# A graph network on one core: a shorter ring of gathered rows, bias sums moved between engines, two groups fetched row by row by SyncE

## The chip, the cores and the metric

One core of a Trainium2 chip runs the whole program as one launch. The metric is device time in microseconds, the median of several executions. The engines have queues of their own: PE (matrix products), DVE (vector work), ACT (scalar functions), POOL (GpSimd, which here issues the gathers) and SP (SyncE, which issues the other transfers). They meet in semaphores: an instruction waits until a count is reached, and work and transfers raise counts when they end.

## The reference

A graph of 3125 nodes with 128 features and 103125 directed edges, sorted by destination. The first layer is attention over the edges with a dense block behind it, the second a message layer with radial weights; each is added to its input and normalised.

```python
# first layer, per edge (src -> dst), 4 heads of 32
alpha = sum(q[dst] * k[src], -1) / sqrt(32)
a     = softmax of alpha over the edges of one dst
conv  = segment_sum(a * v[src], dst) + x @ Wskip.T + bskip
out2  = layer_norm(conv @ Wout.T + bout + x) * ln1_w + ln1_b
out4  = layer_norm(relu(out2 @ W1.T + b1) @ W2.T + b2 + out2) * ln2_w + ln2_b
x     = layernorm(x + out4)
# second layer, per edge, 32 channels of one scalar and one vector
xs, xv = s @ W_up0, v @ W_up1                  # per node
h   = silu(silu(emb(edge_weight) @ w0 + b0) @ w1 + b1)
w   = (h @ w2 + b2).reshape(-1, 4, 32)
m0, m1 = w0 * xs[src], w1 * xs[src] * Y1       # Y1: direction of the edge
m2, m3 = w2 * xv[src], w3 * dot(xv[src], Y1)
out = segment_sum of them over dst, @ W_out, / 16
x   = layernorm(x + out)
```

## The kernel before

The edges lie in 806 tiles of 128, and four tiles make a group (the code's quad): 202 groups, NQ, of which the last has two real tiles. Both layers are a pass over the groups. Around them stand a set-up (to about 64 us), a dense stage on 8 chunks of nodes (about 1545 to 1642 us), and a last sum and normalisation (from 2980 us).

*Set-up.* PE makes k, v and q of all nodes, DVE adds their biases, and SP stores them to tables in DRAM: `kv_tab` (L354) and `q_tab` (L360). For each edge the distance of its destination from the first of its tile is needed along the free axis: SP loads `dst_rows` and `first_rows` as arrays of 101 partitions with 8 tiles in each (L356, L357), DVE subtracts them (L970), SP stores the difference as `rel_far` (L363).

*Pass one.* POOL gathers the k and v rows of each tile by an indirect DMA (L472), one instruction for a tile, into a ring of RING = 20 groups. Group q waits for `msg_ready`, that is until DVE has weighed group q - RING (L1043). Group 4 waits first for `q_out`, which here counts the `q_tab` and the `rel_far` stores. SP brings, for each group, the destinations' distances to all partitions (`rel`, L371) and four windows of 128 q rows at a start that is read from memory (`qwin`, L376: a load of four numbers, then for each window a register operation, a move and the DMA). ACT makes one-hot matrices of the distances, PE multiplies them with the windows (L524), DVE multiplies with k (L1024), sums to scores (L1034), and, a batch of 8 groups later, when the batch's softmax chain has run, weighs v (L1043). PE sums the messages by destination (L533), DVE adds them to `acc` (L1060). The order of each engine's work is written out by hand, in slots of one group: `product`, `scores`, `weigh`, `add_tile` and steps of the chain.

At the end of pass one SP loads the node features twice into ring slots that are free (`xc` at L427 when 186 groups are weighed, `xb` at L431 when 190 are) and four rows of biases and factors (L429); POOL adds the output bias to the one (L478) and the second norm's bias to the other (L480), and raises `xb_ready`. The dense stage waits for one and for two of these.

*Pass two.* The dense stage ends with `up_tab` (L436), the rows that the edges fetch. POOL has cleared `acc` when the chunks have used it (L482), waits until `up_tab` is stored, and gathers its rows (L490) into a ring of the same 20 groups; group q waits for `g_used`, that is until DVE has done L1341 of group q - RING. SP loads the radial inputs of two groups n at a time (L445, two DMAs), each pair waiting until the pair two before has been used. PE makes the weights of the two groups (L679, L685, L693, L696), DVE the messages (L1327 to L1348), PE sums them by destination (L707), and DVE adds them to `acc` (L1312).

```python
for q in range(NQ):                                   # POOL, pass two
    if q >= RING:
        pool.wait_ge(g_used, q - RING + 1)
    for k in real_tiles(q): ...                       # L490
for n in range(NQ // 2):                              # SP, pass two
    if n >= 2:
        sp.wait_ge(h1_mm, n - 1)
    for half in range(2): ...                         # L445
```

Of the kernel before, what the change touches and what calls it, by code (L numbers as in the profile page):

```python
# [14 lines left out]
P = 128  # L15
F32 = mybir.dt.float32
BF16 = mybir.dt.bfloat16
# [10 lines left out]
QT = 4  # L28
# [8 lines left out]
RING = 20  # L37
# [17 lines left out]
RP, RT = 101, 8  # L55
BIG = 1e38
assert NQ % 2 == 0 and H * BT == P and NT * P >= E and RP * RT == NT and 4 * NT <= NW
# [63 lines left out]
WEIGH_SLOTS = weigh_slots()  # L121

# [8 lines left out]
SKIPS = [*range(20, 34, 2)]  # L131

# [9 lines left out]
def build(nc, a, out):  # L142
    with ExitStack() as ctx:
# [61 lines left out]
        centring = sb("centring", [P, P])  # L205
        b2rep = sb("b2rep", [P, QT, D], BF16)
# [9 lines left out]
        def wt(off, n=P):  # L216
# [14 lines left out]
        dst_rows = yvec[0:RP, 0:RT * P].bitcast(I32)  # L231
        first_rows = yvec[0:RP, RT * P:RT * P + RT].bitcast(I32)
        rel_rows = yvec[0:RP, RT * P + 2 * RT:RT * P + 2 * RT + RT * P // 2].bitcast(BF16)
# [11 lines left out]
        xc, xb = [rowsf[:, k * 2 * QC:k * 2 * QC + TABLE_TILES * P].rearrange("p (t f) -> p t f", f=D) for k in (2, 6)]  # L245
        skipT = xT[:]
        wskip = wqkv[:, 0:D]
# [3 lines left out]
        row_l2w, row_l2b, row_b2, row_bout = [qwin[:, 3, k, :] for k in range(4)]  # L251
# [23 lines left out]
            sem("rel_ready"), sem("r_ready"), sem("r_out"), sem("emb_sq"), sem("emb_ready"), sem("pad_ready"))  # L275
        yprep, bprep, b2_in, const_ready, rows_ready = sem("yprep"), sem("bprep"), sem("b2_in"), sem("const_ready"), sem("rows_ready")
# [48 lines left out]

        def tile_cols(t):
            return slice(t * P, (t + 1) * P)
# [12 lines left out]
        def _(sp):  # L340
# [22 lines left out]
            sp.dma_start(rel_far.rearrange("(p n) -> p n", p=RP), rel_rows).then_inc(q_out, 16)  # L363
            sp.wait_ge(q_out, 16 * (len(fours) + 1))
# [36 lines left out]
            for q in range(NQ):  # L401
# [24 lines left out]
            sp.wait_ge(msg_ready, 186)  # L426
            sp.dma_start(xc.rearrange("p t f -> p (t f)"), a["x_rows"]).then_inc(ld_x[0], 16)  # L427
            sp.wait_ge(qe_ready, 200)
            sp.dma_start(qwin[:, 3].rearrange("p t f -> p (t f)"), a["row_vecs"].partition_broadcast(P)).then_inc(ld["dense"], 16)  # L429
            sp.wait_ge(msg_ready, 190)  # L430
            sp.dma_start(xb.rearrange("p t f -> p (t f)"), a["x_rows"]).then_inc(ld_x[1], 16)  # L431

# [5 lines left out]


            for n in range(NQ // 2):  # L440
# [20 lines left out]
        def _(pool):  # L461
# [475 lines left out]
        def _(dve):  # L937
# [32 lines left out]
            v.tensor_tensor(rel_rows.rearrange("p (t e) -> p t e", t=RT), dst_rows.rearrange("p (t e) -> p t e", t=RT),  # L970
# [524 lines left out]
```

## Time and profile before

| | |
|---|---|
| median of 3 runs | 3011.64 us (3006.81 to 3016.55) |
| profiled execution | 3012.77 us, span 3011.0 us, 37412 instructions |
| busy: PE, DVE, ACT, POOL | 1861.5, 1669.3, 1266.9, 1582.2 us |
| gathers, pass one (L472) | 806, 951 ns each; idle before them 687.9 us |
| gathers, pass two (L490) | 806, 988 ns each; idle before them 490.8 us |
| mean granted TensorE clock | 0.727 of full speed |

The span runs from the first to the last instruction; the execution's own time is 1.8 us longer. "Busy" counts the time in which an engine executes; issuing a transfer is not busy time for SP, and for POOL the gather instruction counts while it is processed, not until its rows land. An idle time has a releaser, the event that ended it; "issue" stands where the profile shows no event that was waited for, and "remote" where it found none on this core. The clock is that which TensorE was granted, as a share of 2.4 GHz.

### The profile page before, as it was taken

To read this page: it belongs to the slowest core of one execution; us is meant where nothing else is said; L and a number is where in the kernel's file an instruction comes from. 1 tells how busy PE (TensorE), PEld (TensorE's weight loads), DVE (VectorE), ACT (ScalarE), POOL (GpSimd) and SP (SyncE) were. 2 spreads that over 40 slices of the span, in tenths; PEclk is the share of its full clock that TensorE was granted. 3 is DMA by queue.
4 is the path that set the end of the run, shared out by engine and by line. 5 is a ranking of instruction groups with operands and counts; after the bars stand their busy time and mean duration, and the time that the engine had idled before them with its cause. 6 is when DMAs were issued, how large, how long until landed. Compare 5 with 4: busy or idle time off the path is not lost. (4 is left out here: it accounts for less than half of the span.)

```text
span 3011.0 us, 37412 instructions
## 1 busy us (share of the span) xinstructions
PE 1861.5 (62%) x9756; PEld 1447.4 (48%) x9756; DVE 1669.3 (55%) x4939; ACT 1266.9 (42%) x3058; POOL 1582.2 (53%) x1619
## 2 busy tenths in 40 slices
PE   2146445455455555455658147888877778888888
PEld 2144344354444444444545135555555555655566
DVE  2165455455455455455865036565665665566678
ACT  0045545355444455444645023333333343343345
POOL 3625555555555555555202756666666566666630
PEclk7556666666666666656678568888888887888899
DMA  5445554455554455544401211111111111111110
GB/s 184 142 115 139 136 146 134 135 141 144 142 147 130 136 141 147 143 129 136 134 2 32 53 38 45 45 45 46 45 45 45 42 45 44 45 46 45 45 28 23
DMA packets 242818, 271.29 MB, mean 90 GB/s; under 512 B 46292, under 2 KB 201898, under 8 KB 242094
## 3 DMA queue, kind: packets, MB, share of 16 engines
q0 software_dynamic: 64480, 158.57, 19.3%
q1 hardware_dynamic: 178126, 110.33, 13.3%
q8 instruction: 80, 1.31, 0.2%
q14 instruction: 132, 1.08, 0.1%
HBM read 256.57 MB, written 12.15 MB: 89 GB/s over the span
## 5 line engine op out<-in xcount | busy, mean ns | idle before, releaser
L472 POOL DMA_INDIRECT rows<-kv_tab,src_col x806 | 766.3, 951 | 687.9 <-DVE msg L1043 416.9
L490 POOL DMA_INDIRECT rows<-up_tab,src_col x806 | 796.2, 988 | 490.8 <-DVE rows L1341 236.9
L707 PE MATMUL ps<-hotT,rows 128*128 128x128 f32 x3232 | 512.9, 325 | 317.0 <-issue 207.5
L707 PEld LDWEIGHTS ps<-hotT,rows 128*128 128x128 f32 x3232 | 487.4, 235 | 368.8 <-issue 224.7
L524 PE MATMUL ps<-qwin,hotT 128*128 128x128 f32 x1616 | 358.5, 386 | 433.4 <-issue 181.8
L524 PEld LDWEIGHTS ps<-qwin,hotT 128*128 128x128 f32 x1616 | 321.5, 290 | 461.8 <-issue 358.6
L1312 DVE TENSOR_TENSOR acc<-acc,ps 128x256 f32 x808 | 336.4, 416 | 351.5 <-remote 171.5
L1060 DVE TENSOR_TENSOR acc<-acc,ps 128x128 f32 x808 | 227.7, 282 | 414.0 <-remote 326.5
L533 PE MATMUL ps<-hots,msg 128*128 128x128 f32 x1616 | 331.5, 371 | 49.3 <-DVE msg L1043 29.0
L533 PEld LDWEIGHTS ps<-hots,msg 128*128 128x128 f32 x1616 | 292.3, 272 | 80.3 <-DVE msg L1043 49.5
L758 ACT ACTIVATE hotT<-rel,consts 128x512 f32<-128x512 bf16 x202 | 144.5, 715 | 435.6 <-DMA qwin<-q_tab 273.2
L743 ACT ACTIVATE hots<-consts,nrel 128x128 f32<-128x128 f32 x808 | 255.5, 386 | 3.9 <-PE ps L533 3.9
L743 ACT ACTIVATE hotT<-consts,nrel 128x128 f32<-128x128 f32 x808 | 255.7, 390 | 2.7 <-PE ps L707 2.7
L906 ACT ACTIVATE rows<-ps,vecs 128x512 f32<-128x512 f32 x101 | 69.4, 688 | 437.8 <-remote 183.3
L696 PE MATMUL ps<-weights,rows 128*128 128x256 f32 x808 | 249.5, 435 | 0.0
L900 ACT ACTIVATE rows<-ps,vecs 128x512 f32<-128x512 f32 x101 | 69.5, 688 | 390.6 <-remote 157.9
L696 PEld LDWEIGHTS ps<-weights,rows 128*128 128x128 f32 x808 | 148.2, 204 | 114.0 <-issue 100.7
L1024 DVE TENSOR_TENSOR work<-ps,rows 128x512 f32<-128x512 f32 x202 | 137.9, 683 | 91.7 <-remote 67.0
L1329 DVE TENSOR_TENSOR rows<-ps,rows 128x128 f32<-128x128 f32 x202 | 58.0, 287 | 204.3 <-remote 137.8
L1034 DVE TENSOR_REDUCE alpha<-work 128x16 f32<-128x512 f32 x202 | 137.4, 680 | 0.3
L1043 DVE TENSOR_TENSOR msg<-rows,ps 128x512 f32<-128x512 f32 x202 | 136.4, 677 | 0.0
L679 PE MATMUL ps<-rows,weights 16*128 16x512 f32 x202 | 134.1, 748 | 2.9 <-DMA rows<-emb_rows 2.9
(168 smaller groups left out, 2218.0 us busy)
## 6 DMA issues: line engine op xcount, KB each, us to landing
qwin<-q_tab SPq DMA_DIRECT2D x808, 64.0 KB
rel<-rel_far SPq DMA_DIRECT2D x202, 128.0 KB
rows<-kv_tab,src_col POOLq DMA_INDIRECT x806
rows<-up_tab,src_col POOLq DMA_INDIRECT x806
rows<-emb_rows SPq DMA_DIRECT2D x202, 16.0 KB
weights<-r_far SPq DMA_DIRECT2D x25, 128.0 KB
emb_rows<-weights SPq DMA_DIRECT2D x25, 128.0 KB
rows<-in_x_rows SPq DMA_DIRECT2D x2, 1600.0 KB, 6.6
```

Of the source, the lines that this page charges most:

```text
L472: nc.gpsimd.indirect_dma_start(kvr[:, q % RING, k, :], None, kv_tab, bass.IndirectOffsetOnAxis(src_col[:, t:t + 1].bitcast(U32), 0)).then_ ...
L490: nc.gpsimd.indirect_dma_start(upr[:, q % RING, k, :], None, up_tab, bass.IndirectOffsetOnAxis(src_col[:, t:t + 1].bitcast(U32), 0)).then_ ...
L524: mm = pe.matmul(ps[:, 1 + q % 2, k * P:(k + 1) * P], hotT[:, q % TURNS, k, :], qwin[:, q % 4, k, :], start=True, stop=True)
L533: mm = pe.matmul(ps[:, 4 + j % SUMS, k * P:(k + 1) * P], msg0[:, j % 3, k, :], hot_of[:, j % HOTS, k, :], start=True, stop=True)
L696: mm = pe.matmul(to[:, k], h2s[:, u, (2 * half + k) * P:(2 * half + k + 1) * P], wt(W_M2, 2 * P).rearrange("p (s f) -> p s f", s=2), start ...
L707: mm = pe.matmul(ps[:, 4 + 2 * (q % 2) + k // 2, (2 * (k % 2) + m) * P:(2 * (k % 2) + m + 1) * P], left[:, q % 2, k, :], hot2[:, q % 2, k, ...
L743: op = nc.scalar.activation(to[:, k, :], iota, ACT.Square, bias=nrel[:, q * QT + k:q * QT + k + 1])
L758: nc.scalar.activation(to, rel[:, q % RELS, :], ACT.Square, bias=consts[:, K_NEGP:K_NEGP + 1]).then_inc(squareT_ready, 1)
L1024: v.tensor_tensor(work[:, q % 2, :].rearrange("p (t f) -> p t f", t=QT), ps[:, 1 + q % 2, :].rearrange("p (t f) -> p t f", t=QT), kvr[:, q ...
L1034: v.tensor_reduce(to, work[:, q % 2, :].rearrange("p (t h c) -> p t h c", t=QT, h=H), AX.X, ALU.add).then_inc(score_ready, 1)
L1060: v.tensor_tensor(to, to, ps[:, 4 + j % SUMS, k * P:(k + 1) * P], ALU.add).then_inc(acc_step, 1)
L1312: v.tensor_tensor(to, to, ps[:, 4 + 2 * (q % 2) + k // 2, (k % 2) * 256:(k % 2) * 256 + 256] .rearrange("p (m f) -> p m f", m=2), ALU.add) ...
```

## The change

- RING goes from 20 to 16 groups, for both passes.
- `dst_rows` and `first_rows` become arrays of 128 partitions by 808, the second written out for each edge (404 KB instead of 3.2 KB), and `rel_far` is stored from 128 partitions. Its store has a semaphore of its own, `rel_out`; POOL no longer waits for it at group 4, SP does before its first window.
- The node features are loaded during pass one, the rows of biases behind window 14, `xc` behind window 18 to a part of `acc`, `xb` behind window 26 to a buffer of its own. DVE adds the biases in 14 pieces, one at every second slot from 36 to 62 (XROWS). POOL's two adds are gone. `xb_ready` counts to 7 and 14 instead of 1 and 2, and POOL's clearing of `acc` waits for `u1_sb`, too.
- Groups 110 and 199 (SOLO) are not gathered in pass two. SP loads their 1024 row numbers, and behind the loads of radial inputs of n = 3 to 88 it fetches 8 or 16 rows in turn, one DMA of 512 bytes for a row, to the space of `xb`. DVE reads these two groups there, behind semaphores of their own.

```diff
-RING = 20
+RING = 16
+SOLO = (110, 199)
+ROW_CHUNK = 8
+XROWS = [*range(36, 64, 2)]
...
-            sp.dma_start(rel_far.rearrange("(p n) -> p n", p=RP), rel_rows).then_inc(q_out, 16)
-            sp.wait_ge(q_out, 16 * (len(fours) + 1))
+            sp.dma_start(rel_far.rearrange("(p n) -> p n", p=P), rel_rows).then_inc(rel_out, 16)
+            sp.wait_ge(q_out, 16 * len(fours))
+            sp.wait_ge(rel_out, 16)
...
+                if q == 14:
+                    sp.dma_start(row_vecs[:].rearrange("p k f -> p (k f)"), a["row_vecs"].partition_broadcast(P)).then_inc(ld["dense"], 16)
+                if q == 18:
+                    sp.wait_ge(yprep, 12)
+                    sp.dma_start(xc.rearrange("p t f -> p (t f)"), a["x_rows"]).then_inc(ld_x[0], 16)
+                if q == 26:
+                    sp.dma_start(xb[:].rearrange("p t f -> p (t f)"), a["x_rows"]).then_inc(ld_x[1], 16)
...
+            for b in range(2):
+                sp.wait_ge(up_out[b], 16 * len(range(b, NCH, 2)))
+            sp.wait_ge(z_ready, NCH)
+            sp.dma_start(row_numbers, a["solo_src"]).then_inc(ld["src"], 16)
+
+            def fetch_rows(c):
+
+                i, first = divmod(c * ROW_CHUNK, QC)
+                if c == 0:
+                    sp.wait_ge(ld["src"], 32)
+                _, numbers = nc.values_load_multi_w_load_instructions(
+                    row_numbers[0:1, c * ROW_CHUNK:(c + 1) * ROW_CHUNK], engines=(ET.SP,), min_val=0, max_val=N - 1,
+                    skip_runtime_bounds_check_because="sources are node numbers")
+                for r in range(ROW_CHUNK):
+                    k, e = divmod(first + r, P)
+                    sp.dma_start(solo[e:e + 1, i, k, :], up_tab[bass.ds(numbers[r], 1), :]).then_inc(solo_in[i], 16)
...
+                for c in range(max(0, 3 * (n - 3) // 2), min(len(SOLO) * QC // ROW_CHUNK, max(0, 3 * (n - 2) // 2))):
+                    fetch_rows(c)
...
                 if q == 4:
-                    pool.wait_ge(q_out, 16 * (len(fours) + 1))
+                    pool.wait_ge(q_out, 16 * len(fours))
...
-            pool.wait_ge(ld["dense"], 16)
-            pool.wait_ge(ld_x[0], 32)
-            nc.gpsimd.tensor_tensor(xc, xc, row_bout.unsqueeze(1).to_broadcast([P, TABLE_TILES, D]), ALU.add).then_inc(xb_ready, 1)
-            pool.wait_ge(ld_x[1], 32)
-            nc.gpsimd.tensor_tensor(xb, xb, row_l2b.unsqueeze(1).to_broadcast([P, TABLE_TILES, D]), ALU.add).then_inc(xb_ready, 1)
             pool.wait_ge(conv, NCH)
+            pool.wait_ge(u1_sb, NCH)
             nc.gpsimd.memset(acc[:], 0.0).then_inc(acc2_zero, 1)
...
             for q in range(NQ):
+                if q in SOLO:
+                    continue
                 if q >= RING:
                     pool.wait_ge(g_used, q - RING + 1)
...
+            def biased_rows(i):
+                to, row = (xc, row_bout) if i < len(fours) else (xb, row_l2b)
+                ts = slice(fours[i % len(fours)][0], min(fours[i % len(fours)][-1] + 1, TABLE_TILES))
+                dve.wait_ge(ld["dense"], 16)
+                dve.wait_ge(ld_x[i // len(fours)], 32)
+                v.tensor_tensor(to[:, ts, :], to[:, ts, :], row.unsqueeze(1).to_broadcast([P, ts.stop - ts.start, D]), ALU.add).then_inc(xb_ready, 1)
...
+                if q in XROWS:
+                    biased_rows(XROWS.index(q))
...
+                if q in SOLO:
+                    g = solo[:, SOLO.index(q)]
+                    dve.wait_ge(solo_in[SOLO.index(q)], 16 * QC)
+                else:
+                    g = upr[:, q % RING]
+                    dve.wait_ge(rows_in[q % RING], rows2_to(q))
```

On SP, from the last window of pass one to the first loads of pass two, before the change (`rows` is the ring, `qwin` holds the window rows and then the rows of biases, `emb_rows` the radial inputs):

```order
L382 DMA ends<-in_tile_ends 1x528
L427 DMA rows<-in_x_rows 128x3200
L429 DMA qwin<-in_row_vecs 128x512
L431 DMA rows<-in_x_rows 128x3200
L436 DMA up_tab<-exb 128x128
L436 DMA up_tab<-exb 128x4x128 x5
L436 DMA up_tab<-exb 128x3x128
L436 DMA up_tab<-exb 128x128
L445 DMA rows<-emb_rows 8x2x256 x202
```

The same place after the change (`xb` now holds the rows of the two groups, and an ISA row is the register operation of a fetched row):

```order
L392 DMA ends<-in_tile_ends 1x528
L446 DMA up_tab<-exb 128x128
L446 DMA up_tab<-exb 128x4x128 x5
L446 DMA up_tab<-exb 128x3x128
L446 DMA up_tab<-exb 128x128
L453 DMA qwin<-in_solo_src 1x1024
L472 DMA rows<-emb_rows 8x2x256 x8
L460 TENSOR_LOAD qwin
L465 ISA
L465 DMA xb<-up_tab 1x128
L465 ISA
L465 DMA xb<-up_tab 1x128
```

The three loads at the end of pass one are gone from here, a load of row numbers stands ahead of the first radial inputs, and from the fourth pair (n = 3) on fetched rows stand behind each pair, eight to a TENSOR_LOAD. The whole queue of SP grows from 2160 to 4423 rows.

On POOL, from its start to the first gathers that wait for a freed slot, before:

```order
L472 DMA rows<-kv_tab,src_col 128x256 [waits kv_out4,kv_out3,kv_out5,kv_out2,kv_out6,kv_out1,kv_out7,kv_out0,ld_src]
L472 DMA rows<-kv_tab,src_col 128x256 x15
L472 DMA rows<-kv_tab,src_col 128x256 [waits q_out]
L472 DMA rows<-kv_tab,src_col 128x256 x63
L472 DMA rows<-kv_tab,src_col 128x256 [waits msg_ready]
```

And after:

```order
L501 DMA rows<-kv_tab,src_col 128x256 [waits kv_out4,kv_out3,kv_out5,kv_out2,kv_out6,kv_out1,kv_out7,kv_out0,ld_src]
L501 DMA rows<-kv_tab,src_col 128x256 x15
L501 DMA rows<-kv_tab,src_col 128x256 [waits q_out]
L501 DMA rows<-kv_tab,src_col 128x256 x47
L501 DMA rows<-kv_tab,src_col 128x256 [waits msg_ready]
```

Sixteen gathers fewer stand between the wait for `q_out`, which no longer counts `rel_far`, and the first wait for DVE.

## Rows read from the trace of the kernel before

**Rows 1.** The page: busy us (share of the span) and instructions.
```profile
PE 1861.5 (62%) x9756; PEld 1447.4 (48%) x9756; DVE 1669.3 (55%) x4939; ACT 1266.9 (42%) x3058; POOL 1582.2 (53%) x1619
```

**Rows 2.** Busy time by stage, columns in the first line.
```profile
core 0: us, PE busy (x) PEld busy (x) DVE busy (x) ACT busy (x) POOL busy (x), PEclk, DMA share, GB/s
64.00:144.00 80.00, 11.95 (x48) 10.44 (x48) 8.36 (x9) 9.39 (x13) 60.09 (x64) 0.52 0.55 159
192.00:1454.00 1262.00, 647.75 (x3951) 569.41 (x3951) 673.12 (x1872) 620.81 (x1509) 689.42 (x726) 0.65 0.51 140
1642.00:1758.00 116.00, 33.66 (x87) 18.44 (x87) 11.12 (x33) 11.68 (x27) 87.21 (x92) 0.53 0.20 53
2902.00:2980.00 78.00, 76.65 (x425) 54.86 (x424) 71.92 (x227) 46.08 (x114) 0.26 (x1) 0.98 0.02 4
```

**Rows 3.** The chain of waits from 1640 us: start, length, what.
```profile
1663.63 14.09 issue
1679.70 16.94 issue
1697.13 21.91 issue
1720.35 21.10 issue
```

**Rows 4.** Timeline of SyncE's queue, q_tab rows: start, length, line, count.
```profile
99.78 14.70 SPq L376 DMA_DIRECT2D qwin<-q_tab  x4
703.06 3.76 SPq L376 DMA_DIRECT2D qwin<-q_tab  x4
1459.50 1.88 SPq L376 DMA_DIRECT2D qwin<-q_tab  x4
```

**Rows 5.** Timeline of POOL, pass one; idle before, releaser in brackets.
```profile
26.97 1.09 POOL L472 DMA_INDIRECT rows<-kv_tab,src_col  x1 [26.52 <-issue]
28.37 0.95 POOL L472 DMA_INDIRECT rows<-kv_tab,src_col  x1 [0.31 <-issue]
63.39 0.95 POOL L472 DMA_INDIRECT rows<-kv_tab,src_col  x1 [16.53 <-DMA rel_far<-yvec]
191.81 0.95 POOL L472 DMA_INDIRECT rows<-kv_tab,src_col  x1 [48.50 <-DVE msg L1043]
```

**Rows 6.** Two DVE lines by stage: ns min, median, max; first, last start.
```profile
L1024 DVE TENSOR_TENSOR work<-ps,rows x182: 672/684/692, 191.5 to 1452.5; 128x512 f32<-128x512 f32 x182
L1024 DVE TENSOR_TENSOR work<-ps,rows x8: 672/684/686, 1457.3 to 1498.9; 128x512 f32<-128x512 f32 x8
L1327 DVE TENSOR_TENSOR rows<-rows,yvec x177: 545/552/618, 1786.3 to 2900.9; 128x384 f32<-128x384 f32 x177
L1327 DVE TENSOR_TENSOR rows<-rows,yvec x19: 550/552/553, 2907.0 to 2980.1; 128x384 f32<-128x384 f32 x19
```

**Rows 7.** Timeline of SyncE's queue at the start.
```profile
29.21 22.30 SPq L360 DMA_DIRECT2D q_tab<-rows  x7
```

**Rows 8.** Timeline of DVE in the set-up and behind the first stream.
```profile
48.54 1.23 DVE L970 TENSOR_TENSOR yvec<-yvec 101x1024 bf16<-101x1024 int32 x1 [19.93 <-DMA yvec<-in_first_rows]
151.63 0.69 DVE L1024 TENSOR_TENSOR work<-ps,rows 128x512 f32<-128x512 f32 x1 [19.59 <-remote]
```

**Rows 9.** DMA issues by line: count, KB each, median us to landing.
```profile
acc<-in_r_col SPq DMA_DIRECT2D x1, 404.0 KB, 8.7
rows<-in_x_rows SPq DMA_DIRECT2D x2, 1600.0 KB, 6.6
```

**Rows 10.** Timeline of DVE at the end of pass one.
```profile
1479.06 0.41 DVE L1111 TENSOR_TENSOR_SCAN fw<-same,scr 128x128 f32<-128x128 f32 x1
1479.39 7.09 DVE L1112 TENSOR_TENSOR_SCAN bw<-same,scr 128x128 f32<-128x128 f32 x1
1503.30 0.28 DVE L1060 TENSOR_TENSOR acc<-acc,ps 128x128 f32 x1
1503.50 5.46 DVE L1071 TENSOR_TENSOR same<-dst_lanes 128x129 f32<-128x129 int32 x1
```

**Rows 11.** Timeline of POOL, end of pass one and start of pass two.
```profile
1479.22 6.99 POOL L478 TENSOR_TENSOR rows<-rows,qwin 128x3200 f32<-128x3200 f32 x1 [24.59 <-DMA qwin<-in_row_vecs]
1501.87 6.94 POOL L480 TENSOR_TENSOR rows<-rows,qwin 128x3200 f32<-128x3200 f32 x1 [15.66 <-DMA rows<-in_x_rows]
1642.62 0.97 POOL L490 DMA_INDIRECT rows<-up_tab,src_col  x1 [27.33 <-DMA up_tab<-exb]
```

**Rows 12.** SyncE's emb_rows loads over the span: ns min/median/max.
```profile
L445 SPq DMA_DIRECT2D rows<-emb_rows x202: 263/276/973, 1640.7 to 2951.0; - x101
```

More of the change, by code:

```diff
@@ L54 @@
 HS = BT + 1
-RP, RT = 101, 8
 BIG = 1e38
-assert NQ % 2 == 0 and H * BT == P and NT * P >= E and RP * RT == NT and 4 * NT <= NW
+assert NQ % 2 == 0 and H * BT == P and NT * P >= E and 4 * NT <= NW
 assert all(0 < e - s <= BQ for s, e in zip(STARTS, STOPS)) and QT * (NQ - 1) < REAL
@@ L205, in build @@
         centring = sb("centring", [P, P])
+        xb = sb("xb", [P, TABLE_TILES, D])
+        row_vecs = sb("row_vecs", [P, 4, D])
         b2rep = sb("b2rep", [P, QT, D], BF16)
@@ L230, in build @@
         hotf = rowsf[:, RING * QC:RING * QC + 16 * QC]
-        dst_rows = yvec[0:RP, 0:RT * P].bitcast(I32)
-        first_rows = yvec[0:RP, RT * P:RT * P + RT].bitcast(I32)
-        rel_rows = yvec[0:RP, RT * P + 2 * RT:RT * P + 2 * RT + RT * P // 2].bitcast(BF16)
+        dst_rows, first_rows = [yvec[:, k * NT:(k + 1) * NT].bitcast(I32) for k in range(2)]
+        rel_rows = yvec[:, 2 * NT:2 * NT + NT // 2].bitcast(BF16)
         kvr = rowsf.rearrange("p (s t f) -> p s t f", s=RING, t=QT)
@@ L244, in build @@
         zT = hotf[:, 14 * QC:15 * QC]
-        xc, xb = [rowsf[:, k * 2 * QC:k * 2 * QC + TABLE_TILES * P].rearrange("p (t f) -> p t f", f=D) for k in (2, 6)]
+        xc = acc[:, 0, 0:TABLE_TILES * P].rearrange("p (t f) -> p t f", f=D)
         skipT = xT[:]
+        solo = xb[:].rearrange("p t f -> p (t f)")[:, 0:len(SOLO) * QC].rearrange("p (s t f) -> p s t f", s=len(SOLO), t=QT)
+        row_numbers = qwin[0:1, 0:2].rearrange("p b t f -> p (b t f)").bitcast(I32)
         wskip = wqkv[:, 0:D]
@@ L250, in build @@
         wup = qwin[:, 2, 0, :]
-        row_l2w, row_l2b, row_b2, row_bout = [qwin[:, 3, k, :] for k in range(4)]
+        row_l2w, row_l2b, row_b2, row_bout = [row_vecs[:, k, :] for k in range(4)]
         bst = fw[:, 0:CT * 6].rearrange("p (t s) -> p t s", s=6)
@@ L324, in gathers_to, with rows2_to @@
             return 16 * sum(len(real_tiles(i)) for i in range(q % RING, q + 1, RING))
+        def rows2_to(q):
+            return gathers_to(NQ - 1 - (NQ - 1 - q % RING) % RING) + 16 * sum(len(real_tiles(i)) for i in range(q % RING, q + 1, RING) if i not in SOLO)
         def tile_cols(t):
@@ L425, in _ @@
             batch_rows(BATCHES - 1)
[L426 to L431, printed above, removed]
             for j in range(NCH):
@@ L969, in _ @@
             dve.wait_ge(ld["graph"], 64)
-            v.tensor_tensor(rel_rows.rearrange("p (t e) -> p t e", t=RT), dst_rows.rearrange("p (t e) -> p t e", t=RT),
-                            first_rows.unsqueeze(2).to_broadcast([RP, RT, P]), ALU.subtract).then_inc(rel_ready, 1)
+            v.tensor_tensor(rel_rows, dst_rows, first_rows, ALU.subtract).then_inc(rel_ready, 1)
             dve.wait_ge(ld["const"], 16)
@@ L1252, in third_input @@
                 dve.wait_ge(za_ready, j + 1)
-                dve.wait_ge(xb_ready, 2)
+                dve.wait_ge(xb_ready, 2 * len(fours))
                 dve.wait_ge(conv, j + 1)
@@ L1275, in _ @@
             attended(1)
-            dve.wait_ge(xb_ready, 1)
+            dve.wait_ge(xb_ready, len(fours))
             first_sum(0)
@@ L1387 @@
     "consts": (P, K_N), "vecs": (P, V_N), "weights": (P, W_N), "wqkv": (P, 3 * D), "bqkv": (3 * D,), "xT": (P, NW),
-    "src_col": (P, NT), "dst_col": (P, NT), "dst_first": (NT,), "dst_rows": (RP, RT * P), "first_rows": (RP, RT), "dst_lanes": (BATCHES * P, P + 2),
+    "src_col": (P, NT), "dst_col": (P, NT), "dst_first": (NT,), "dst_rows": (P, NT), "first_rows": (P, NT), "dst_lanes": (BATCHES * P, P + 2),
     "tile_ends": (BATCHES, 4 * H * HS), "r_col": (P, NT), "attr_col": (P, 3 * NT), "mlp_b2": (1, D),
-    "x_rows": (P, TABLE_TILES * P), "row_vecs": (4 * D,),
+    "solo_src": (1, len(SOLO) * QC), "x_rows": (P, TABLE_TILES * P), "row_vecs": (4 * D,),
 }
@@ L1451, in layout @@
     a["src_col"] = src.reshape(NT, P).T
+    a["solo_src"] = np.concatenate([src[q * QC:(q + 1) * QC] for q in SOLO]).reshape(1, -1)
     tiles = dst[1:-1].reshape(NT, P)
@@ L1454, in layout @@
     a["dst_first"] = tiles[:, 0]
-    a["dst_rows"] = tiles.reshape(RP, RT * P)
-    a["first_rows"] = tiles[:, 0].reshape(RP, RT)
+    a["dst_rows"] = tiles.reshape(P, NT)
+    a["first_rows"] = np.repeat(tiles[:, 0], P).reshape(P, NT)
     around = np.empty((BATCHES, H, BT, P + 2), np.int32)
```

7 lines of the change are left out of this document (3 added, 4 removed).

## The prediction

> **What bounds the kernel now.** I read the page's busy shares first [rows 1]. No engine is full: PE 62%, DVE 55%, POOL 53%. So the share says little, and the next view is busy time by stage [rows 2]. It shows two kinds of stretch. Where POOL gathers without a pause (64 to 144 us, 1642 to 1758 us), PE and DVE are busy for 12 and 8 of 80 us, and for 34 and 11 of 116 us: almost nothing is computed. Where POOL has ended (2902 to 2980 us), PE is busy for 76.65 of 78 us. The steady stretches lie between.
>
> The third view is the chain of waits at the start of pass two [rows 3]: it runs through DVE, with holes of 14 to 22 us put down to "issue", that is, to nothing the profile names. SyncE shows the same from its side: four q_tab rows take 1.88 us to issue when POOL has ended, 14.70 us deep in the first stream, and 3.76 us in the steady part of pass one [rows 4]. I read this as one effect: some microseconds into an unbroken run of gathers every other engine gets its instructions slowly, until POOL pauses. A gather is 0.95 us [rows 5], and 64 of them fill the 80 us [rows 2]: 1.25 us each, 5.0 us for a group of four tiles.
>
> The fourth view gives the pace, as starts of one DVE line [rows 6]. Pass one: (1452.5 - 191.5)/181 = 6.97 us a group; without gathers (1498.9 - 1457.3)/7 = 5.94, of which one stretched instruction (D below) is 6.7/7, so 4.98. Pass two: (2900.9 - 1786.3)/176 = 6.33 us with gathers, (2980.1 - 2907.0)/18 = 4.06 without. A group computed without gathers beside it is thus 2.0 us cheaper in pass one and 2.3 us in pass two, and the two opening streams, in which POOL fills the ring, are the dearest places of the program.
>
> **The change part by part**, in time order. The sum is made against the profiled execution, 3012.77 us (span 3011.0, 1.8 us around it), 1.1 us above the median 3011.64.
>
> *A. Start and ring of pass one: -29.* Before, POOL gathers 16 tiles from 26.97 us, waits 16.53 us for rel_far, and from 63.39 us fills the other 16 groups, 64 gathers, to 143.3 us; then it waits 48.50 us for the first freed slot [rows 2, 5]. The first wait is there because dst_rows and first_rows, with 101 partitions, hold SyncE's queue (22.30 us for seven q_tab issues behind them) and reach DVE at 48.5 us [rows 7, 8]; an array of the same 404 KB with 128 partitions lands in 8.7 us [rows 9], and POOL no longer waits for rel_far at all. So the stream now runs through from 26.97 us for 64 gathers, 64 x 1.25 = 80.2, to 107.2 us: 36.1 us earlier. Against that, product 4 stood at 151.6 us, 8 us behind the stream's end, and the eight up to 191.5 us took (191.5 - 151.6)/8 = 5.0 us each [rows 6, 8]; now I expect one or two fewer 8 us behind the stream's end, 1.4 x 5.0 = 7: 36 - 7 = 29. Bounds: no product lost, -36; the set-up squeezed behind the stream (4 products), -15.
>
> *B. End of pass one: +8.* With 16 slots four groups fewer are left when POOL ends: 4 x (6.97 - 4.98).
>
> *C. Bias and loads put into pass one: +8.* Fourteen DVE pieces, twelve at 0.68 us (the 128x512 of the line in rows 6) and two at 0.28 us (128x128 [rows 10]), are 8.7 us. DVE is busy for 673 of 1262 us there [rows 2], so its gaps can cover some; the cover is not sure, as a piece may stand where the batch's chain waits: I take 5 (0 to 9). The two x_rows loads, 6.6 us each on an idle machine [rows 9], now lie among the gathers and can hold up windows: 0 to 13, I take 3, as SyncE's windows run ahead by three groups.
>
> *D. POOL's two adds go: -12.* While they run, 6.99 and 6.94 us [rows 11], one DVE scan takes 7.09 us where the like one before it takes 0.41, and one compare takes 5.46 us where a 128x128 operation takes 0.28 [rows 10]: 6.7 + 5.2 = 11.9. DVE has no gap there, so this is on the path. What is late next is DVE itself. The memset, now also behind u1_sb, has the 27.33 us that POOL waited before pass two's first gather [rows 11] and costs nothing; without that cover it would cost its own length.
>
> *E. Opening stream of pass two: -13.* Before, it is 92 gathers, 115 us from 1642.62 [rows 2, 11]: 20 groups of ring and three freed meanwhile. With 16 it is 76, 16 x 1.25 = 20 us shorter. About one group less is computed in it (holes of 14 to 22 us [rows 3], one to a group), to be made up at 4.1 to 6.3 us: -15. SyncE's added wait for up_tab and the load of 1024 row numbers stand ahead of the first emb_rows load, which PE waits for: 0 to +4, I take +2.
>
> *F. End of pass two: +9.* Four groups fewer behind POOL's last gather: 4 x (6.33 - 4.06).
>
> *G. Two groups without gathers: -4.5.* 2 x (6.33 - 4.06). DVE's waits for them come late enough: the rows are spread over n = 3 to 88, the first group's last row goes out near n = 45, its use is at n = 55.
>
> *H. SyncE's 1024 one-row fetches: +10.* Behind each pair of emb_rows loads stand 12 rows on average, and the next pair is queued behind them; PE waits for that, and DVE for PE. A row of pass one (a register operation, a move and a DMA) costs 1.88/4 = 0.47 us free, 3.76/4 = 0.94 us in the steady part, 14.70/4 = 3.7 us deep in a stream [rows 4]. An emb_rows DMA is 0.28 us [rows 12]; a load of row numbers I put at one row. Twelve rows, 1.5 such loads and two emb_rows loads: 6.9 us free, 13.2 us at 0.94, against two groups' 12.66 us. So at the steady price it just does not fit, at the free one it fits twice, and emb_rows is asked for two pairs ahead. Bounds: 0 and +60 (13.2 and a little more, 0.7 us on each of 86 pairs). I take +10, nearer the free row than the steady one, as a late pair holds up consumption, POOL then waits for its slots and SyncE runs free again.
>
> Sum: -29 + 8 + 8 - 12 - 13 + 9 - 4.5 + 10 = -23.5; 3012.8 - 23.5 = 2989.3. I forecast 2989 us.
>
> The trace puts a group at 6.33 us with gathers against 4.06 without [rows 6], with PE, which shares nothing with POOL that the profile names, slowed like the rest [rows 2]. The Trainium skill (SBUF — State Buffer, Who interferes with whom) speaks against a reading by which gathers as such hold up computing: DMA never contends with a compute engine, PE and ACT never wait on anyone, and only DVE and GpSimd share a port pair. By that rule the length of a stream would cost nothing by itself, much as in the second rival below. PE's 12 busy microseconds of 80 do not bear it out.
>
> **The rivals.**
> *SyncE becomes the bound of pass two (slower).* If SyncE is choked for longer than I think, a pair takes over 12.66 us. POOL streams 10.0 us for two groups; were 8 us of these choked at 3.7 us a row, 2.2 rows would go out in them, and the other 9.8, with 1.3 us of loads, take 5.9 us: 13.9 us, +1.25 on each of 86 pairs, +107; with the other terms (without H) 3012.8 - 33.5 + 107 = 3086. It decides from about 6.7 us choked in a pair. For it: the row at 14.70 us, and the 13.2 us above. Against it: the steady part's streams are short, and POOL's waiting gives SyncE its pace back. Half of it ends near 3030. The Trainium skill (DMA: Bandwidth & Descriptors, Rules for kernel authors) points this way: many small transfers are to be coalesced, as under 64 KB one pays mostly overhead; a fetched row is 512 B.
>
> *The ring is neutral.* The choking could be a cost per gather and not per unbroken run: then the same gathers cost the same wherever they lie, A shrinks to the 16.5 us that POOL waits for rel_far, and B, E's -15 and F vanish: -16.5 + 8 - 12 + 2 - 4.5 + 10 = -13, 3000 us. For it: the steady stretch loses 2.3 us a group in short streams too. Against: DVE's 11 of 116 us in the long stream is far worse than its 673 of 1262 us.
>
> *The start gains little.* If the set-up that used POOL's pause before 63 us is now choked as a whole, A is -15, and with C at its upper end (22) the sum is -23.5 + 14 + 14 = +4.5: 3017, no change.
>
> **How the numbers follow.** Forecast with its terms inside their bounds 0.55 (own range 2965 to 3003), ring neutral 0.17 (2990 to 3010), start gains little 0.10 (3000 to 3020), SyncE the bound 0.18 (3010 to 3100, its middle form likelier than the full one). A measurement of this kernel can't tell 0.3%, 9 us, from no change: 3002.6 to 3020.7 is the same. Faster: 0.54 + 0.11 + 0.02 = 0.67; same: 0.01 + 0.06 + 0.08 + 0.03 = 0.18; slower: 0.15, all of the first rival. The range for 8 in 10 leaves out a fifth, most of it on the first rival's side: 2958 to 3032.
>
> **What would show it.** A: POOL's wait of 16.53 us gone, the first stream's end near 107 us, POOL's next gather near 162 us instead of 191.81. D: no DVE scan above 1 us near the end of pass one. E: the stream from pass two's start ends some 95 us after it began, not 115. F: 13 to 15 groups on DVE behind POOL's last gather, where 18 were. H: PE waits for emb_rows at most a few times; a pace above 6.33 us between groups 6 and 176, and less behind 176, would make the first rival right. If pass one's stream ends at 107 us and POOL's next gather comes after 180 us, term A is wrong; if the stream of pass two is shorter and its first ten groups are not earlier, E is.

## The result

The changed kernel is slower: 3055.84 us (median of 6, 3049.16 to 3058.84) against 3012.18 us (median of 6), a ratio of 1.0139 with a 95% interval of 1.0122 to 1.0156. I had forecast 2989 us and a range up to 3032. The profiled execution took 3051.48 us, its span is 3049.7 us.

The page of the changed kernel first: busy time, and of the groups of instructions POOL's gathers in pass two and PE's sums, which answer to L490 and L707 of before. The columns are count, busy us, mean ns, idle us before and its main releaser.

```profile
PE 1888.9 (62%) x9756; PEld 1477.5 (48%) x9756; DVE 1667.2 (55%) x4953; ACT 1267.2 (42%) x3058; POOL 1549.7 (51%) x1609
...
L517 POOL DMA_INDIRECT rows<-up_tab,src_col x798 | 776.4, 973 | 585.4 <-DVE rows L1380 347.4
L734 PE MATMUL ps<-hotT,rows 128*128 128x128 f32 x3232 | 553.1, 342 | 348.4 <-DVE rows L1387 302.1
```

Beside [rows 1] the shares have hardly moved. POOL gathers less and waits 95 us more (490.8 before), mostly for DVE; PE needs 342 ns for a sum instead of 325. Neither says where it happened. For that I set the starts of the same DVE instructions of both traces side by side, and the forecast's sum up to the same point:

| start of | before | after | moved | forecast up to here |
|---|---|---|---|---|
| product of group 12, pass one | 191.5 | 159.0 | -32.4 | A: -29 |
| product of group 180 | 1358.2 | 1334.4 | -23.9 | A and C: -21 |
| first message, pass two | 1649.4 | 1628.0 | -21.4 | A to D: -25 |
| message of group 6 | 1786.3 | 1748.0 | -38.3 | A to E: -38 |
| message of group 180 | 2890.5 | 2924.6 | +34.1 | with G, H: -32.5 |
| message of group 201 | 2980.1 | 3020.1 | +40.0 | with F: -23.5 |

Up to group 6 of pass two the sum holds, if not each of its terms. Between groups 6 and 180, exactly where SyncE fetches rows, 72 us are lost that were to be 5.5.

The start, on POOL's timeline of the changed kernel (start, length, idle time before with its releaser); the rows answer to [rows 5] and the last of [rows 11]:

```profile
27.32 1.08 POOL L501 DMA_INDIRECT rows<-kv_tab,src_col  x1 [26.86 <-issue]
107.07 0.95 POOL L501 DMA_INDIRECT rows<-kv_tab,src_col  x1 [0.30 <-issue]
159.39 0.95 POOL L501 DMA_INDIRECT rows<-kv_tab,src_col  x1 [51.37 <-DVE msg L1076]
...
1621.60 0.95 POOL L517 DMA_INDIRECT rows<-up_tab,src_col  x1 [22.50 <-DMA up_tab<-exb]
1711.14 0.94 POOL L517 DMA_INDIRECT rows<-up_tab,src_col  x1 [0.30 <-issue]
1718.90 0.95 POOL L517 DMA_INDIRECT rows<-up_tab,src_col  x1 [6.82 <-DVE rows L1380]
```

No wait for rel_far any more; the first stream ends at 108 us, and the next gather follows at 159.39 us instead of 191.81. In pass two the opening stream is 90 us long instead of 115.

The steady part of pass two: the DVE line that answers to L1327, groups 6 to 182 (group 110 in the second row, as its rows lie in `xb`; columns as in [rows 6]), and the groups behind the last fetch. Below, at the end of pass one, the scan that answers to the stretched one of [rows 10], and the products behind POOL's last gather there.

```profile
L1366 DVE TENSOR_TENSOR rows<-rows,yvec x176: 549/552/609, 1748.0 to 2934.7; 128x384 f32<-128x384 f32 x176
L1366 DVE TENSOR_TENSOR rows<-xb,yvec x1: 551/551/551, 2452.7 to 2452.7; 128x384 f32<-128x384 f32 x1
...
L1366 DVE TENSOR_TENSOR rows<-rows,yvec x11: 551/552/609, 2875.3 to 2934.7; 128x384 f32<-128x384 f32 x11
...
L1145 DVE TENSOR_TENSOR_SCAN bw<-same,scr x2: 386/386/387, 1467.9 to 1501.1; 128x128 f32<-128x128 f32 x2
L1057 DVE TENSOR_TENSOR work<-ps,rows x5: 672/684/684, 1458.1 to 1483.0; 128x512 f32<-128x512 f32 x5
```

(2934.7 - 1748.0)/176 = 6.74 us a group, where [rows 6] give 6.33; behind the last fetch (2934.7 - 2875.3)/10 = 5.9 us. The scan's longest is 387 ns where it was 7.09 us.

Is SyncE late with the radial inputs, as term H and the first rival had it? Its own lines in pass two, who waited for them, and a stretch of its timeline:

```profile
L472 SPq DMA_DIRECT2D rows<-emb_rows x202: 264/288/579, 1621.2 to 2991.0; - x101
  PE ps L706: 4.4, 1
```

```profile
2207.89 0.63 SPq L472 DMA_DIRECT2D rows<-emb_rows  x2
2209.50 13.23 SPq L465 DMA_DIRECT2D xb<-up_tab  x16
2222.78 0.63 SPq L472 DMA_DIRECT2D rows<-emb_rows  x2
2224.41 4.88 SPq L465 DMA_DIRECT2D xb<-up_tab  x8
2235.29 0.63 SPq L472 DMA_DIRECT2D rows<-emb_rows  x2
```

It is not. PE waits for radial inputs once, 4.4 us, at the very start, as before (2.9). From the issue of a pair's second load to PE's first use of the pair I find 19.1 us at least and 23.6 us at the median over n = 5 to 87 (before: 18.9 and 22.4). SyncE is full with 16 rows (13.23 us and straight on to the next pair) and idle for 6 us behind 8; it keeps up. Yet the others are slower. What it costs them was the question for the experiments.

### The profile page after: what moved, and what is told of

Its sections match the earlier page's. It is cut to its first block and busy times, and to the rows that moved or that the text cites. A ratio compares the mean times of both kernels' runs of the same rounds, so it can differ in the third digit from the quotient of the medians.

```text
span 3049.7 us, 40631 instructions
## 1 busy us (share of the span) xinstructions
PE 1888.9 (62%) x9756; PEld 1477.5 (48%) x9756; DVE 1667.2 (55%) x4953; ACT 1267.2 (42%) x3058; POOL 1549.7 (51%) x1609
## 5 line engine op out<-in xcount | busy, mean ns | idle before, releaser
L517 POOL DMA_INDIRECT rows<-up_tab,src_col x798 | 776.4, 973 | 585.4 <-DVE rows L1380 347.4
L734 PE MATMUL ps<-hotT,rows 128*128 128x128 f32 x3232 | 553.1, 342 | 348.4 <-DVE rows L1387 302.1
L734 PEld LDWEIGHTS ps<-hotT,rows 128*128 128x128 f32 x3232 | 523.2, 251 | 395.6 <-DVE rows L1387 339.9
L723 PE MATMUL ps<-weights,rows 128*128 128x256 f32 x808 | 230.3, 408 | 0.0
L723 PEld LDWEIGHTS ps<-weights,rows 128*128 128x128 f32 x808 | 137.8, 190 | 98.9 <-issue 88.1
L712 PE MATMUL ps<-rows,weights 128*128 128x512 f32 x202 | 154.4, 861 | 3.5 <-ACT rows L927 3.5
```

The source lines that it names most:

```text
L517: nc.gpsimd.indirect_dma_start(upr[:, q % RING, k, :], None, up_tab, bass.IndirectOffsetOnAxis(src_col[:, t:t + 1].bitcast(U32), 0)).then_ ...
L712: pe.matmul(ps[:, 1, :], wt(W_M1), h1s[:, n % 2, :], start=True, stop=True).then_inc(h2_mm, 1)
L723: mm = pe.matmul(to[:, k], h2s[:, u, (2 * half + k) * P:(2 * half + k + 1) * P], wt(W_M2, 2 * P).rearrange("p (s f) -> p s f", s=2), start ...
L734: mm = pe.matmul(ps[:, 4 + 2 * (q % 2) + k // 2, (2 * (k % 2) + m) * P:(2 * (k % 2) + m + 1) * P], left[:, q % 2, k, :], hot2[:, q % 2, k, ...
```

## The experiments

The runs were made in four rounds, and the kernel before did not take the same time in each: 3020 us in the first, 3064 in the second, 3020 and 3015 in the later ones. So I compare ratios to the kernel before of the same round, and traces for the pace.

### Without the fetches

POOL gathers groups 110 and 199 as well, SyncE fetches nothing; all else of the change stays.

```diff
-                for c in range(max(0, 3 * (n - 3) // 2), ...):
-                    fetch_rows(c)
...
-                if q in SOLO:
-                    continue
```

> The changed kernel without SyncE's row fetches: all 202 groups are gathered by POOL; ring of 16, 128-partition loads, DVE's bias pieces and the load of row numbers stay. Measured so far: before 3012, changed 3056; in the changed kernel's trace groups 6 to 180 of pass two take 6.76 us each, before 6.35, which is +72 us, while everything up to group 6 is 38 us earlier. Theory F (the fetches cost it): the pace goes back to about 6.35 us, time 3056 - 72 = 2984 us (2975 to 2995), below the kernel before by some 28 us. Theory R (a ring of 16 makes the steady part of pass two slower by itself): the pace stays near 6.75, time 3045 to 3060.

Measured: 0.9919 (0.9890 to 0.9948), 2992.67 us against 3020.23. Theory F. Between the 1.0139 of the changed kernel and this lie 0.022, some 66 us. Theory R, that the ring of 16 slows the steady part, falls: the pace is 6.36 us. A second time, beside later runs:

> The changed kernel without fetches once more, on the chip of the two runs behind it: 0.992 of before, or less on a chip where before is slower.

0.9904 (0.9876 to 0.9933). The rest of the change is thus a gain of 0.8 to 1%, 24 to 29 us, where the sum without G and H has 29.

### Fetches that nothing uses

As the changed kernel, but POOL gathers the two groups, too, and DVE reads those.

```diff
-                if q in SOLO:
-                    continue
...
-                    g = solo[:, SOLO.index(q)]
+                g = upr[:, q % RING]
```

> The changed kernel with the fetches kept and used by nothing: POOL gathers groups 110 and 199 as well. What two groups without gathers are worth: by my term G 4.5 us, so 3060 us; if POOL paces pass two by its own stream, two groups of 5 us, 3066. If leaving the two groups out is what upsets the ring (theory R2: the ring's slots are then freed out of step), it falls to about 2985.

1.0164 (1.0136 to 1.0193); later 1.0135 (1.0114 to 1.0155):

> The full fetches used by nothing, again, as the upper end on this chip: 1.016 of before, 24 thousandths over the run without fetches.

Leaving the two groups out is worth 0.0025 or nothing that can be told (my term G of 4.5 us is 0.0015), so it isn't that which upsets the ring. The fetches themselves cost 0.0245 over the run without, 74 us of 3020.

### What in a fetch is dear

A fetch is, for 8 rows, one load of row numbers and, for each row, a register operation, a move and a DMA whose address is in a register. Four kernels on the base of the one without fetches, with gathers for all groups and nothing using the rows: fixed addresses (1024 DMAs, no loads, no register work), loads kept but seven rows of eight at fixed addresses, numbers loaded once (a move and a DMA for each row), and no transfers at all but 6400 waits on a semaphore that has been reached, which stand in the trace as 3114 instructions.

```diff
# fixed addresses
+                    sp.dma_start(solo[e:e + 1, i, k, :], up_tab[first + r:first + r + 1, :]).then_inc(solo_in[i], 16)
# loads kept
+                    row = up_tab[bass.ds(numbers[r], 1), :] if r == 0 else up_tab[first + r:first + r + 1, :]
# numbers loaded once
+                if c == 0:
+                    fetched.extend(nc.values_load_multi_w_load_instructions(row_numbers[0:1, 0:ROW_CHUNK], ...)[1])
# waits alone, behind each pair of loads
+                    for _ in range(2 * (3 * ROW_CHUNK + 1)):
+                        sp.wait_ge(ld["src"], 32)
```

> As the run with fetches used by nothing, but the 1024 one-row DMAs have fixed addresses: one instruction for a row instead of three, and no loads of row numbers; 1024 instructions instead of 3200, the same transfers. Theory T (the cost is with the transfers): as that run, 3056 to 3066. Theory I (the cost is with SyncE's instructions, whatever they do): a third of the 75 us, 3005 to 3015. Theory L (SyncE comes late with the radial inputs): SyncE is then done in a third of the time and nothing is left, 2984.

> As the run without fetches, but at the places of the fetches SyncE carries out 3200 instructions that move nothing, waits on a semaphore that has long been reached. Theory I: as with fetches, 3050 to 3065. Theory T: as without them, 2984.

> As the run with fetches used by nothing (1.0164 of before), but the row numbers are loaded and turned into addresses once: the 1024 DMAs take their addresses from registers, with one move before each, and fetch the same eight rows over and over. 2048 instructions instead of 3200, and no further loads of numbers. Fixed addresses cost 18 us, 3200 waits 30 us, the fetches 74 us over the run without any. If it is a count (9 ns for an instruction, 9 more for a transfer): 28 us, 1.001 of before. If it is addresses from registers: near the full 74 us, 1.016. If it is the loads of numbers and the register operations: near the 18 us of fixed addresses, 0.998.

The first gave 0.9978 (0.9955 to 1.0002), 3011 us, the second 1.0018 (1.0002 to 1.0033), 3022 us: 18 and 30 us over the run without fetches of their round. Theory T has both wrong (3056 to 3066, and 2984 us): instructions that move nothing cost, and as many transfers with fixed addresses cost a quarter of what the fetches do. Theory I has the first right (3005 to 3015) and the second too dear (3050 to 3065): it is not a mere count of instructions. The third gave 1.0060 (1.0041 to 1.0078), in the round in which the kernel before is slower, which left its place open. So it ran again with the ends and the missing fourth in one round:

> Fetches used by nothing, all 128 loads of row numbers kept, but of eight rows only the first takes its address from a register; the other seven have fixed addresses. If the loads of numbers are what is dear beside the transfers: near the full fetches, 1.012 to 1.016 of before where those give 1.016. If the addresses from registers are: near the fixed addresses with an eighth of the difference, 1.000 where those give 0.998.

> Addresses from registers, numbers loaded once, again, now beside the other two on one chip. If addresses from registers are dear: 1.010 to 1.016, over the run with loads. If the cost goes by the count of instructions alone (2048 of 3200, with 18 us for the transfers): 1.002.

> Fixed addresses, again, as the lower end on this chip: 0.998 of before, 6 thousandths over the run without fetches.

Measured: fixed addresses 0.9969 (0.9944 to 0.9994), loads kept 1.0046 (1.0022 to 1.0070), numbers loaded once 1.0064 (1.0036 to 1.0093), the full fetches 1.0135. I had set loads and addresses against each other; both carry a part, 0.008 and 0.010 above fixed addresses, and together they make the 0.017 of the full fetch. None is the culprit.

The traces order them. Busy time in the same 900 us of pass two (1850 to 2750 us) for, in this order: the kernel before, without fetches, fixed addresses (the later run), waits alone, numbers loaded once and loads kept (the later runs), full fetches (the later run), the changed kernel. Columns as in [rows 2]: PE, PEld, DVE, ACT, POOL, then the clock.

```profile
1850.00:2750.00 900.00, 726.32 (x3276) 510.56 (x3274) 551.15 (x1704) 352.65 (x853) 564.54 (x570) 0.83 0.17 45
```

```profile
1850.00:2750.00 900.00, 712.55 (x3250) 503.95 (x3251) 549.55 (x1697) 350.68 (x849) 558.83 (x566) 0.85 0.16 45
```

```profile
1850.00:2750.00 900.00, 711.79 (x3191) 510.44 (x3190) 538.87 (x1662) 343.96 (x829) 548.10 (x553) 0.82 0.16 44
```

```profile
1850.00:2750.00 900.00, 715.23 (x3179) 506.39 (x3179) 536.65 (x1658) 342.29 (x828) 542.38 (x553) 0.81 0.16 44
```

```profile
1850.00:2750.00 900.00, 696.32 (x3105) 496.08 (x3103) 527.15 (x1623) 334.41 (x810) 532.16 (x542) 0.82 0.16 43
```

```profile
1850.00:2750.00 900.00, 697.48 (x3118) 499.32 (x3117) 530.12 (x1633) 337.41 (x816) 534.26 (x542) 0.82 0.16 43
```

```profile
1850.00:2750.00 900.00, 715.01 (x3030) 505.29 (x3029) 512.71 (x1582) 327.12 (x788) 511.99 (x527) 0.75 0.15 42
```

```profile
1850.00:2750.00 900.00, 701.63 (x3044) 503.89 (x3043) 514.89 (x1589) 327.95 (x793) 510.44 (x525) 0.76 0.16 42
```

Read POOL's count, the gathers in 900 us: 570, 566, 553, 553, 542, 542, 527, 525. I added up the lengths of SyncE's own instructions in that window: 41, 41, 258, 272, 298, 334, 425 and 432 us. The order is the same: the longer SyncE is at work beside the gathers, the slower everyone is, whether it moves data or only waits on something that is there. It is not proportional (13 gathers for the first 217 us, 26 for the next 167). Fixed addresses and waits keep it at work for much the same time (258 and 272 us) and leave the same 553 gathers, so no run shows that a transfer costs more than the instruction that issues it.

Read also the clock: 0.75 with full fetches, 0.85 without. PE is busy for 715.01/(527/4) = 5.43 us a group there, without fetches for 712.55/(566/4) = 5.04. Of the 0.47 us that a group loses (6.83 against 6.36), 0.39 us are thus PE working slower, and the rest PE waiting. (The second run without fetches has 725.78/(568/4) = 5.11 in this window, which leaves 0.32.) What PE waits for has changed, too: in this window DVE holds up its sums for 182.1 us with full fetches and for 85.2 without, and the waits put down to "issue" fall from 103.7 to 2.9 us. The clock alone is not the loss: with the numbers loaded once or the loads kept it is 0.82, PE works 5.14 and 5.15 us a group, and of the 0.28 us that a group loses (6.64 against 6.36) 0.10 us are PE working longer. Whether the waits lower the clock or the clock makes the waits, the rows don't say.

### Fetches where nothing is gathered

SyncE's rows, 16 to a pair, stand behind the loads of n = 91 to 100, half of them after POOL's last gather.

```diff
-                for c in range(max(0, 3 * (n - 3) // 2), ...):
+                for c in range(max(0, 2 * (n - 91)), max(0, 2 * (n - 90))):
```

> No fetches at n = 3 to 88; instead SyncE fetches 16 rows, used by nothing, behind each of the pairs n = 91 to 100, most of them after POOL's last gather. All groups are gathered. Beside gathers 12 rows a pair cost 0.47 us a group (6.83 against 6.36). Theory P (SyncE's instructions cost others something only while POOL streams): from POOL's end on groups take 4.06 us as they do without fetches. Theory A (they cost it always, or PE waits for SyncE's late loads): 4.06 + 0.47 x 16/12 = 4.7 us, 7 us more over the last 11 groups that have fetches beside them.

2987.38 us in one run, where the run without fetches of that round has a median of 2990.01. SyncE's timeline, one stretch beside gathers and one after them (POOL's last gather began at 2893.2), and then the pace of DVE from there on, of this kernel and, last, of the one without fetches:

```profile
2867.70 12.99 SPq L465 DMA_DIRECT2D xb<-up_tab  x16
...
2897.09 7.31 SPq L465 DMA_DIRECT2D xb<-up_tab  x16
```

```profile
L1361 DVE TENSOR_TENSOR rows<-rows,yvec x11: 551/555/558, 2898.0 to 2939.9; 128x384 f32<-128x384 f32 x11
```

```profile
L1359 DVE TENSOR_TENSOR rows<-rows,yvec x11: 552/556/559, 2899.3 to 2941.5; 128x384 f32<-128x384 f32 x11
```

(2939.9 - 2898.0)/10 = 4.19 us with fetches, (2941.5 - 2899.3)/10 = 4.22 without. Theory P: more rows per group than in the changed kernel, and no cost that this one run shows. (80 of the 160 rows fell behind the last gather, fewer than I had meant; these are the ones that count here.) In these two stretches a row takes SyncE 0.81 us beside gathers and 0.46 us after them, its share of the loads of numbers included, so the hold is on both: SyncE's instructions and everyone else's.

### The parts of term A

The kernel before with the layout in 128 partitions alone (ring of 20, POOL's adds, no fetches):

```diff
-            sp.dma_start(rel_far.rearrange("(p n) -> p n", p=RP), rel_rows).then_inc(q_out, 16)
+            sp.dma_start(rel_far.rearrange("(p n) -> p n", p=P), rel_rows).then_inc(rel_out, 16)
```

> The kernel before, with one part of the change: dst_rows, first_rows and rel_far in 128 partitions and a semaphore of its own for rel_far; ring of 20, no fetches, POOL's adds as before. Of my -29 us for the start this is the layout's share. POOL's stream then runs from 27 us for 80 gathers, to 127 us instead of 143: 16 us gained, 0.995 of before, if the stream decides; if the set-up is squeezed by the missing pause, nothing is gained, 1.000.

0.9956 (0.9940 to 0.9973), 13.5 us: as expected. Its POOL, behind the stream of 80 gathers:

```profile
182.36 0.95 POOL L472 DMA_INDIRECT rows<-kv_tab,src_col  x1 [55.25 <-DVE msg L1042]
```

The stream ends 55.25 us ahead, at 127 us, and the next gather is 9 us earlier than before. The other 23 us up to 159.39 I put down to the ring, as what is left.

### The opening streams

If an unbroken stream holds everyone up, it should be cut. In pass one by a wait that lets POOL be at most 4 groups ahead of DVE's products while the ring fills, in pass two by a ring of 8; both on the base without fetches.

```diff
                 if q >= RING:
                     pool.wait_ge(msg_ready, q - RING + 1)
+                elif q > 4:
+                    pool.wait_ge(prod_ready, q - 4)
...
+RING2 = 8                       # in place of RING in pass two
```

> The changed kernel without fetches; in pass one POOL may not be more than 4 groups ahead of DVE's products while it fills the ring for the first time (a wait on the products for groups 5 to 15), so that the unbroken stream of 64 gathers from 27 us falls apart. Theory of the opening stream: the 52 us that POOL waits behind the stream go, the products of groups 0 to 12 come at 5 to 7 us each from 50 us on instead of 159 us at group 12: 25 to 40 us gained, 0.98 of before. Rival (every gather costs the same wherever it lies): the choking is only moved behind group 12, no gain, 0.992.

> The changed kernel without fetches (0.992 of before; 2993 us on a chip where before is 3020), and the ring of pass two cut from 16 to 8 groups; pass one keeps 16. Theory of the opening stream (its length costs, its slots are not needed later): from 20 to 16 groups the start of pass two up to group 6 became 17 us shorter and its end 9 us longer; 8 groups fewer give -34 + 18 = -16 us, 0.987 of before, at an unchanged pace of 6.36 us. Rival (a short ring starves DVE): the pace rises above 6.5 us and the time above 3010, over 0.997 of before.

0.9772 (0.9755 to 0.9788) and 0.9794 (0.9778 to 0.9811), in the round in which the kernel before takes 3064 us. The base did not run in it, so I read the traces. Starts of products up to 130 us, with POOL's lead bound, and then of the base:

```profile
L1056 DVE TENSOR_TENSOR work<-ps,rows x13: 665/684/692, 49.5 to 127.1; 128x512 f32<-128x512 f32 x13
```

```profile
L1054 DVE TENSOR_TENSOR work<-ps,rows x6: 691/692/693, 50.9 to 125.1; 128x512 f32<-128x512 f32 x6
```

Thirteen products where the base has six (eight in its first run); product 12 comes at 127.1 us, in the base at 158.9 to 162.1. At the last product this run is still 28 us ahead of the one with the ring of 8 in pass two, of the same round (1481.5 against 1509.3 us), so the steady part gives little of it back. In pass two, ring of 8 and then the base again, messages from the first on:

```profile
L1360 DVE TENSOR_TENSOR rows<-rows,yvec x12: 549/552/595, 1654.1 to 1757.1; 128x384 f32<-128x384 f32 x12
```

```profile
L1359 DVE TENSOR_TENSOR rows<-rows,yvec x8: 547/555/557, 1630.2 to 1754.8; 128x384 f32<-128x384 f32 x8
```

Twelve groups in 103 us where the base makes eight in 125. From the first message to the last it is 1298.6 us (base 1325.9 and 1327.4), 27 to 29 us less, where I had expected 16. The rival falls: the pace stays at 6.37 us (565 gathers in the 900 us from 1850 us on).

Both together, and a step further:

> Without fetches, POOL at most 4 groups ahead in the first filling of pass one, and a ring of 8 groups in pass two. If the two are independent, they add: -28 us and -27 us by the traces of each alone, 0.018 below the run without fetches on the same chip. If the gain of one is what the other gave (both only move the choking), 0.009 below.

> The same one step further: 3 groups ahead in pass one, a ring of 6 in pass two. By the opening stream's theory two slots less are -12 + 4.5 = -7 us more and one group of lead about -3; if 6 slots no longer cover what POOL's pauses and DVE's holes take, the pace of pass two rises above 6.5 us and it is slower than with 8 and 4.

0.9695 (0.9658 to 0.9731) and 0.9674 (0.9646 to 0.9703), beside the base's 0.9904 of the same round: 2928.17 and 2922.53 us, where the kernel before takes 3019.91. The two gains add (0.0209, 63 us; the traces alone had given 28 and 27, and against the base of this round they give 28 up to the last product and 35 from the first message to the last). A ring of 6 does not starve DVE; by these intervals 6 and 3 can't be told from 8 and 4. Steady part of the last, as above:

```profile
1850.00:2750.00 900.00, 712.61 (x3280) 505.30 (x3279) 554.06 (x1711) 354.18 (x858) 561.13 (x570) 0.85 0.16 45
```

570 gathers in 900 us, as in the kernel before: the deep ring was no use in the steady part.

## Why the prediction was wrong

- **A (-29): right.** Product 12 moved by 32.4 us, and the runs share it out: the layout brings 9 us up to POOL's next gather, and the shorter stream is left for the rest. The seven q_tab issues behind the loads took 22.30 us [rows 7] and take 7.04 us now, and 7.70 us in the run with the layout alone. The Trainium skill (DMA: Bandwidth & Descriptors, Why a DMA increments its semaphore by 16 and not by 1) gives the number of engines that a DMA uses as the largest one up to 16 that divides the slowest dimension of both of its sides, so 1 for 101 partitions and 16 for 128; these times fit that, though no row here counts the engines.
- **C (+8): right,** 8.5 us from product 12 to product 180. **B (+8) and D (-12): 6 us off together,** +2.5 us from there to the first message of pass two where I had -4. The miss lies ahead of the last product (1498.9 us before, 1483.0 now): +8.0 us up to it, where B and the stretched scan's 6.7 us were to give +1; behind it -5.5 us, as D's compare (5.2) had it. B's 4.98 us for a group without gathers was too low: behind POOL's last gather the changed kernel, with no stretched scan, takes (1483.0 - 1458.1)/4 = 6.2 us. Whether the stretched scan was on the path stays open. It is gone, 387 ns at most. That it went with POOL's adds agrees with what the Trainium skill (SBUF — State Buffer, Who interferes with whom) states of the port pair that DVE and GpSimd share, an exclusive lock for a whole instruction.
- **E (-13): right,** 17 us, with the stream 25 us shorter. **F (+9): right in size,** +5.9 us in the changed kernel from group 180 on, 12 to 14 in the runs without fetches. **G (-4.5):** not to be told from nothing. That the sum stood so close at group 6, -38.3 for -38, is luck in part: A and E gave 7 us more than forecast, B and D 6 less. (Two slips in the working change nothing: 64 x 1.25 is 80.0, and the choked time that decides in the first rival comes to 6.6 us.)
- **H (+10) failed.** By the ratios it is 66 to 74 us, outside its own bounds of 0 to 60, and between groups 6 and 180 72 us stand against the 5.5 of G and H. The step that was wrong is not the price of a row but whom it is charged to. I asked only whether SyncE gets its rows done within a pair, found that they fit at the free price and just do not at the steady one, and put +10 down to late pairs. It does get them done, and the radial inputs are as early as before. But its instructions beside the gathers make the groups slower for all the other engines, 6.74 us instead of 6.33, and that cost was in no term. The trace of before held the hint: in its streams every engine was slow at once, SyncE too [rows 2, 4]. I read that as what POOL does to SyncE, and not as something all draw on, to which SyncE's 3200 instructions add.
- **The first rival** came out on its side, between its middle form (3030) and its full one (3086), but its mechanism did not occur: no late load, and no pace set by SyncE's own queue. Its price was right by accident. The sign that I had named for it, a pace above 6.33 us up to group 176 and less behind it, did come (6.74 and 5.9), but SyncE's own bound and a cost to everyone beside it both give that sign.
- **The second rival (the ring is neutral) fell:** cutting the streams further brought another 63 us. So did the reading by which the length of a stream costs nothing: the bound lead and the short ring show it by the gain.

What stays open is what is shared. The runs show the loss where gathers stand on one side and SyncE's instructions on the other, and that loads of numbers, addresses from registers, waits and DMAs with fixed addresses each bring a part. They don't show the resource, nor which engine it reaches first, nor how much of the loss is the clock's own.

## What to carry to other kernels

In this kernel a long unbroken run of gathers is paid for by all the other engines. Let the gathering engine run only as far ahead as the consumers need (here 3 groups, 6 slots), above all when a ring is first filled. Work on an idle queue beside such gathers isn't free merely because its results come in time: charge what it adds to everyone. The place to look is the count of work done in a fixed window of the steady part, not who waits for the queue.

## What the runs showed of the hardware

- 3114 instructions of SyncE that only waited on a reached semaphore, beside gathers, made the program 30 us longer; 80 rows fetched after the last gather left the pace of the groups as it was (4.19 us against 4.22).
- A one-row DMA with its address from a register, its share of the loads of numbers included, took SyncE 0.46 us when nothing was gathered and 0.81 us in a stretch beside gathers.
- Up to 130 us, while the ring fills, thirteen products were computed with POOL held to 4 groups' lead, and six to eight without.
- Four row numbers took SyncE 0.30 us to load (the median of 202 loads before the change), eight 0.78 us (the median in the changed kernel); the ten loads of eight after the last gather took 0.78 us, too.
